# Edge counts of a graph layer by windows of 14 rows and 9 source blocks, five chunks to a group

## The diff under test

Windows have 14 rows (90 windows, 30 full rounds instead of 27 with a short last one), sources are cut into 9 blocks of 139, so that 126 partitions and 139 columns of a bank are used; a group is five chunks. The window of a destination is found by a multiplication and a shift in place of a shift. ScalarE does the takes of a round ahead of its casts and sums, and the low splits are set one round later. VectorE reads a window's range with a plain register load. The stored log counts have 1260 rows, and the last tile's loads and stores cover 98 rows in place of 128. The warm-up has 23 matmuls of 278 columns for 20 of 314.

```diff
-J = 6
+J = 5
-WIN = 16
+WIN = 14
+BLK = 9
+KEYS = WIN * BLK
 NW = (N + WIN - 1) // WIN
 KW = 3
-ROUNDS = (NW + KW - 1) // KW
-LAST_KW = NP // WIN - (ROUNDS - 1) * KW
-BLK = P // WIN
+ROUNDS = NW // KW
 SB = (N + BLK - 1) // BLK
-WARM = 20
+WARM = 23
-LO_AT = [-1] * HIS + [at + 1 for at in HI_AT[HIS:]]
+LO_AT = [-1] * HIS + [at + 1 + (at >= 0) for at in HI_AT[HIS:]]
...
-PICKS_AT, SUMS_AT, MEAN_AT, SQUARES_AT, VAR_AT, SCALE_AT, RELU_AT, BACK_AT = 3, 5, 10, 11, 15, 18, 19, ...
+PICKS_AT, SUMS_AT, MEAN_AT, SQUARES_AT, VAR_AT, SCALE_AT, RELU_AT, BACK_AT = 3, 6, 11, 12, 17, 20, 21, ...
...
@@ def scalar(act):
+            take(WORK[0][0])
             split_hi(HIS - 1)
-            for item in WORK[0]:
+            for item in WORK[0][1:]:
                 take(item)
...
-                nc.scalar.activation(logs[r % LOG_SLOTS][:, 0:kw, :].rearrange("p k c -> p (k c)"),
-                                     wbank[r % 2][:, 0:kw * SB], ACT.Ln, bias=tiny[:, :], scale=COUNT_SCALE
+                nc.scalar.activation(logs[r % LOG_SLOTS][0:KEYS, :, :].rearrange("p k c -> p (k c)"),
+                                     wbank[r % 2][0:KEYS, 0:KW * SB], ACT.Ln, bias=tiny[0:KEYS, :], scale=COUNT_SCALE
                                      ).then_inc(logs_done, 1)
-                for n, at in enumerate(HI_AT):
-                    if at == r:
-                        split_hi(n)
-                (sum_of_x and sum_of_squares of this round)
...
                 for item in WORK[r + 1]:
                     take(item)
+                for n, at in enumerate(HI_AT):
+                    if at == r:
+                        split_hi(n)
+                (sum_of_x and sum_of_squares of this round)
@@ def vector(dve):
-            step(nc.vector.tensor_scalar(dw_i[:, :], dst_i[:, :], WIN.bit_length() - 1, None, ALU.arith_shift_right))
+            step(nc.vector.tensor_copy(dwf[:, :], dst_i[:, :]))
+            step(nc.vector.tensor_scalar(dw_i[:, :], dwf[:, :], float(WIN_MUL), None, ALU.mult))
+            step(nc.vector.tensor_scalar(dw_i[:, :], dw_i[:, :], BLK_SHIFT, None, ALU.arith_shift_right))
...
-                both = dve.value_load(win_range[0:1, 0, w:w + 1], min_val=1, max_val=CH * PACK - 1)
+                dve.reg_load(packed_reg, win_range[0:1, 0, w:w + 1])
+                both = dve.snap(packed_reg, min_val=1, max_val=CH * PACK - 1)
@@ def tensor(pe):
-                            last = nc.tensor.matmul(bank[:, k * SB:(k + 1) * SB], hot[:, slot, j, 0, 0:P],
+                            last = nc.tensor.matmul(bank[0:KEYS, k * SB:(k + 1) * SB], hot[:, slot, j, 0, 0:KEYS],
                                                     hot[:, slot, j, 1, 0:SB], start=False, stop=False,
                                                     skip_group_check=True)
```

More of the change, by code:

```diff
@@ L35 @@
 WIN_SLOTS = SLOTS + 2
-WIN = 16
+WIN = 14
+BLK = 9
+KEYS = WIN * BLK
 NW = (N + WIN - 1) // WIN
 KW = 3
-ROUNDS = (NW + KW - 1) // KW
-LAST_KW = NP // WIN - (ROUNDS - 1) * KW
-assert 1 <= LAST_KW <= KW
+ROUNDS = NW // KW
+assert NW % KW == 0 and KEYS <= P
 LOG_SLOTS = 4
-BLK = P // WIN
 SB = (N + BLK - 1) // BLK
@@ L49 @@
 BLK_MUL = (1 << BLK_SHIFT) // SB + 1
+WIN_MUL = (1 << BLK_SHIFT) // WIN + 1
+assert all((n * WIN_MUL) >> BLK_SHIFT == n // WIN for n in range(N)) and N * WIN_MUL < 1 << 24
 assert all((n * BLK_MUL) >> BLK_SHIFT == n // SB for n in range(N)) and N * BLK_MUL < 1 << 24
-PACK = 64
+PACK = 128
 assert CH // J < PACK and CH * PACK < 1 << 24
@@ L162 @@
     LO_AT[_n] = max(LO_AT[_n], LO_AT[_n - 1] + (LOADS[_n][0] != KM))
-PICKS_AT, SUMS_AT, MEAN_AT, SQUARES_AT, VAR_AT, SCALE_AT, RELU_AT, BACK_AT = 3, 5, 10, 11, 15, 18, 19, AT[("B", H - 2, KT - 1)] + 1
+PICKS_AT, SUMS_AT, MEAN_AT, SQUARES_AT, VAR_AT, SCALE_AT, RELU_AT, BACK_AT = 3, 6, 11, 12, 17, 20, 21, AT[("B", H - 2, KT - 1)] + 1
 M0_AT = AT[("M", H - 1, KT - 1)] + 1
@@ L272, in store_logs @@
                 sp.wait_ge(logs_done, r + 1)
-                kw = KW if r < ROUNDS - 1 else LAST_KW
-                rows = dram["L"][r * KW * WIN:(r * KW + kw) * WIN, :].rearrange("(k d) (a c) -> (d a) k c", k=kw, a=BLK)
-                sp.dma_start(rows, logs[r % LOG_SLOTS][:, 0:kw, :]).then_inc(logs_stored[r % LOG_SLOTS], 16)
+                rows = dram["L"][r * KW * WIN:(r + 1) * KW * WIN, :].rearrange("(k d) (a c) -> (d a) k c", k=KW, a=BLK)
+                sp.dma_start(rows, logs[r % LOG_SLOTS][0:KEYS, :, :]).then_inc(logs_stored[r % LOG_SLOTS], 16)
             def load_part(n, k):
@@ L355, in gpsimd @@
             for w in range(WIN_SLOTS):
-                iota(win_iota[:, w, 0, 0:P], [[1, P]], w * P).then_inc(win_keys, 1)
+                iota(win_iota[:, w, 0, 0:KEYS], [[1, KEYS]], w * KEYS).then_inc(win_keys, 1)
             pool.wait_ge(vals_done, 1)
@@ L362, in gpsimd @@
                 pool.wait_ge(win_done, (w - WIN_SLOTS) // KW + 1)
-                iota(win_iota[:, w % WIN_SLOTS, 0, 0:P], [[1, P]], w * P).then_inc(win_keys, 1)
+                iota(win_iota[:, w % WIN_SLOTS, 0, 0:KEYS], [[1, KEYS]], w * KEYS).then_inc(win_keys, 1)
         def scalar(act):
@@ L475, in scalar @@
                     take(item)
+                for n, at in enumerate(HI_AT):
+                    if at == r:
+                        split_hi(n)
+                for t in range(NT):
+                    if r == SUMS_AT + t // 3:
+                        sum_of_x(t)
+                    if r == SQUARES_AT + t // 3:
+                        sum_of_squares(t)
         def vector(dve):
@@ L593, in vector @@
             chunk_reg = dve.alloc_register("dve_chunk")
+            packed_reg = dve.alloc_register("dve_packed")
             def one_hots(w):
-                both = dve.value_load(win_range[0:1, 0, w:w + 1], min_val=1, max_val=CH * PACK - 1)
+                dve.reg_load(packed_reg, win_range[0:1, 0, w:w + 1])
+                both = dve.snap(packed_reg, min_val=1, max_val=CH * PACK - 1)
                 dve.reg_mov(chunk_reg, both // PACK)
@@ L627, in vector @@
             for r in range(ROUNDS):
-                for w in range(KW * r, min(KW * r + KW, NW)):
+                for w in range(KW * r, KW * r + KW):
                     one_hots(w)
@@ L790, in open_bank @@
             def open_bank(r):
-                width = 2 if r < ROUNDS - 1 else LAST_KW * SB
-                return nc.tensor.matmul(wbank[r % 2][:, 0:width], zero16[:, 0:P], zero16[:, 0:width], start=True,
+                return nc.tensor.matmul(wbank[r % 2][:, 0:2], zero16[:, 0:P], zero16[:, 0:2], start=True,
                                         stop=False, skip_group_check=True)
@@ L798, in tensor @@
                 bank = wbank[r % 2]
-                for w in range(KW * r, min(KW * r + KW, NW)):
-                    k = w - KW * r
+                for k in range(KW):
+                    w = KW * r + k
                     groups = pe.value_load(win_range[0:1, 1, w:w + 1], min_val=1, max_val=CH // J)
@@ L944, in sync, with load_logs @@
             sp.dma_start(beta[:, :], io["beta"].partition_broadcast(P)).then_inc(row_in, 16)
-            def load_logs(t, n):
+            def load_logs(t, n, rows=P):
                 sp.wait_ge(logs_used, n + 1)
-                sp.dma_start(logs[:, :], dram["L"][bass.ds(t * P, P), 0:N]).then_inc(logs_in, 16)
+                sp.dma_start(logs[0:rows, :], dram["L"][bass.ds(t * P, rows), 0:N]).then_inc(logs_in, 16)
             def to_columns(n, a):
@@ L969, in sync @@
                 sp.wait_ge(logs_masked, t + 1)
-                sp.dma_start(dram["L"][t * P:(t + 1) * P, 0:N], logs[:, :]).then_inc(logs_back, 16)
+                sp.dma_start(dram["L"][t * P:t * P + rows_of(t), 0:N], logs[0:rows_of(t), :]).then_inc(logs_back, 16)
                 sp.wait_ge(logs_back, 16 * (t + 1))
                 if t + 1 < NT:
-                    load_logs(t + 1, t + 1)
+                    load_logs(t + 1, t + 1, rows_of(t + 1))
                 to_columns(t, t % 2)
@@ L986, in sync @@
                 n = NT * h + NT - 2
-                load_logs(NT - 1, n + 1)
+                load_logs(NT - 1, n + 1, LAST)
                 to_columns(n, 0)
@@ L1454, in mask @@
                 dve.wait_ge(logs_in, 16 * t + 16)
-                nc.vector.scalar_tensor_tensor(out=logs[:, :], in0=logs[:, :], scalar=NONE_SCALE, in1=logs[:, :],
+                p = rows_of(t)
+                nc.vector.scalar_tensor_tensor(out=logs[0:p, :], in0=logs[0:p, :], scalar=NONE_SCALE, in1=logs[0:p, :],
                                                op0=ALU.mult, op1=ALU.min).then_inc(logs_masked, 1)
@@ L1683, in build @@
             "A": r32("A_all", [H, P, KT, D]),
-            "L": r32("log_counts", [NP, BLK * SB]),
+            "L": r32("log_counts", [NW * WIN, BLK * SB]),
         }
```

## The computation

```python
q = (x @ Wq + bq).reshape(n, H, OUT_DIM)
k = (x @ Wk + bk).reshape(n, H, OUT_DIM)
v = (x @ Wv + bv).reshape(n, H, OUT_DIM)
alpha = jnp.einsum('ehc,ehc->eh', q[dst], k[src]) / np.sqrt(OUT_DIM)
amax = jax.ops.segment_max(alpha, dst, num_segments=n)
ex = jnp.exp(alpha - amax[dst])
denom = jax.ops.segment_sum(ex, dst, num_segments=n)
attn = ex / denom[dst]
msg = attn[:, :, None] * v[src]
agg = jax.ops.segment_sum(msg, dst, num_segments=n).reshape(n, HC)
x_attn = agg + x @ Wskip + bskip
x_lin = x_attn @ Wlin + blin
h = x_lin + x_attn[:, :OUT_DIM]
# layer norm of h with gamma and beta, added to x
```

## Baseline

| | |
|---|---|
| time, median of 3 | 990.52 us (990.42 to 992.2) |
| the profiled execution's own time | 991.36 us |
| its span in the trace | 989.6 us |
[...]
| TensorE (PE) busy | 978.7 us, 99% |
| TensorE weight loads (PEld) busy | 816.2 us, 82% |
| VectorE (DVE) busy | 617.0 us, 62% |
| ScalarE (ACT) busy | 326.7 us, 33% |
| GpSimd (POOL) busy | 86.6 us, 9% |
| count matmuls | 474 of 157 columns, last one at 176.3 us |
| VectorE's comparisons | 79, 1141 ns each |

### Its profile

How to read it: one execution, slowest core, us unless ns; L and a number is a source line. 1 busy time by engine, 2 the same in 40 slices (tenths; PEclk the granted TensorE clock), 3 DMA queues, 4 the chain that set the end, 5 groups by cost and what they waited for, 6 DMA issues and landing times.

```text
span 989.6 us, 14619 instructions
## 1 busy us (share of the span) xinstructions
PE 978.7 (99%) x5017; PEld 816.2 (82%) x5017; DVE 617.0 (62%) x910; ACT 326.7 (33%) x475; POOL 86.6 (9%) x147
## 2 busy tenths in 40 slices
PE   9999999999999999999999999999999999999997
PEld 6888888888788888788888888888888888888886
DVE  6998988346466666573455656545555662566766
ACT  5455765223122222232222223222222332323342
POOL 3001110005000000010000001011000000050240
PEclk9999999999999999999999999999999999999999
DMA  9796743321244444331333234133233300523334
GB/s 317 245 335 193 239 151 122 112 98 67 86 147 141 137 150 157 112 111 53 96 105 105 84 101 153 42 90 102 86 85 99 105 0 0 180 81 105 105 99 136
DMA packets 79171, 122.03 MB, mean 123 GB/s; under 512 B 8416, under 2 KB 59866, under 8 KB 74519
## 3 DMA queue, kind: packets, MB, share of 16 engines
q1 hardware_dynamic: 54246, 98.20, 30.8%
q10 hardware_dynamic: 23184, 13.38, 5.0%
q0 software_dynamic: 1696, 9.90, 2.9%
HBM read 71.45 MB, written 23.78 MB: 96 GB/s over the span
## 4 chain that ended last, share of the span: by engine, by line
PE 95%; ACT 1%; DMA 1%; DVE 1%; SPq 1%; issue 1%; DVEq 0%; ACTq 0%
PE wps L89 17%; PE wps L90 17%; PE wps L91 17%; PE sps L90 9%; PE sps L91 9%; PE sps L89 9%; PE wbank L807 3%; PE prod L89 3%; PE prod L90 2%; PE prod L91 2%; PE bps L89 1%; PE bps L91 1%; PE bps L90 1%; DMA raw<-in_Wl 1%; PE sps L1149 0%
## 5 line engine op out<-in xcount | busy, mean ns | idle before, releaser
L90 PE MATMUL sps<-hT_lo,qt_hi 128*128 128x512 f32 (+1 forms) x480 | 168.7, 351 | 0.0
L91 PE MATMUL sps<-hT_hi,qt_lo 128*128 128x512 f32 (+1 forms) x480 | 168.4, 351 | 0.0
L89 PE MATMUL sps<-hT_hi,qt_hi 128*128 128x512 f32 (+1 forms) x480 | 168.1, 350 | 0.0
L89 PE MATMUL wps<-g_hi,pt_hi 128*128 128x512 f32 (+1 forms) x400 | 156.3, 391 | 0.9 <-DVE pt_lo L1331 0.9
L90 PE MATMUL wps<-g_lo,pt_hi 128*128 128x512 f32 (+1 forms) x400 | 156.2, 390 | 0.0
L91 PE MATMUL wps<-g_hi,pt_lo 128*128 128x512 f32 (+1 forms) x400 | 155.8, 389 | 0.0
L1303 DVE CUSTOM_DVE_ANT_0 sps<-sps,logs_in 128x1250 f32<-128x1250 f32 x40 | 58.7, 1468 | 110.4 <-PE sps L91 96.0
L1196 ACT CAST pt_hi<-by_col 128x768 fp32r<-128x768 f32 x80 | 57.8, 728 | 179.8 <-DMA by_col<-blocks 151.7
L1315 DVE STREAM_TRANSPOSE blocks<-probs 128x768 f32<-128x768 f32 x80 | 101.5, 1299 | 18.0 <-ACT probs L1181 18.0
L1331 DVE TENSOR_TENSOR pt_lo<-by_col,pt_hi 128x768 fp32r<-128x768 f32 x80 | 67.0, 838 | 72.6 <-ACT pt_hi L1196 72.0
L89 PEld LDWEIGHTS sps<-hT_hi,qt_hi 128*128 128x128 f32 x480 | 90.6, 189 | 14.1
(11 more groups left out here) (242 smaller groups left out, 1448.5 us busy)
## 6 DMA issues: line engine op xcount, KB each, us to landing
logs_in<-log_counts SPq DMA_DIRECT2D x40, 625.0 KB, 3.9
by_col<-blocks SPq DMA_DIRECT2D x80, 96.0 KB, 2.4
by_col<-blocks ACTq DMA_DIRECT2D x80, 96.0 KB, 2.7
log_counts<-logs_in SPq DMA_DIRECT2D x10, 625.0 KB, 3.1
log_counts<-log_round SPq DMA_DIRECT2D x26, 235.5 KB, 4.2
by_col<-blocks SPq DMA_DIRECT2D x80, 64.0 KB, 2.3
by_col<-blocks ACTq DMA_DIRECT2D x80, 64.0 KB, 2.3
raw<-in_Wv SPq DMA_DIRECT2D x4, 1024.0 KB, 9.0
```

The source lines that it names most:

```text
L89: nc.tensor.matmul(out, l_hi, r_hi, start=start, stop=False, skip_group_check=True)
L90: nc.tensor.matmul(out, l_hi, r_lo, start=False, stop=False, skip_group_check=True)
L91: return nc.tensor.matmul(out, l_lo, r_hi, start=False, stop=stop, skip_group_check=True)
```

## Measured

About level: a run takes 0.32% more time than it did.

The kernel after the change takes 994.37 us (median of 11, 992.17 to 996.88) against 991.13 us (median of 11, 989.75 to 992.2) for the kernel before: a ratio of 1.0032, 95% interval 1.0024 to 1.004. The forecast was 986.3. The profiled execution of the kernel after took 993.19 us, with a span of 991.4 us. So the two traces differ by 1.8 us, less than the 3.2 us of the medians: the executions after spread further (mean granted clock 0.993 to 0.999 of full speed; in the profiled executions 0.999 before and 0.997 after).

What follows compares the result with a forecast made beforehand. TensorE was taken to bound the kernel. From 990.5 us, less 4.1 for count matmuls, plus 0.4 for three more rounds, less 0.5 for takes first and a cheaper register load: 986.3 us, range 983.5 to 990.3.

Steps and rivals of the forecast that it cites:

- TensorE bounds the kernel: Whole kernel: TensorE is busy 978.7 of 989.6 us, so only its own instructions and few gaps can move the end.
- A count matmul of 139 columns would cost 61 to 62 ns: Count stage: 474 matmuls at 69 ns become 450 at 62 ns; with 0.9 us for second groups, that saves 4.1 us.
- three more rounds: Count stage: the three additional rounds give back 0.4 us of the saving.
- Weight loads of 126 columns: TensorE's count matmuls: loads may lose the quick 98 ns, but slow loads overlap, as 189 ns loads 110 ns apart show.
- The strongest rival: Count matmuls: slow load and matmul in series, 450 at 62 + 40 ns, about 1004 us; chance 0.1.
- A second group costs 0.3 us: Count windows on TensorE: each window needing a second group adds 0.3 us; say three of them, 0.9 us.
- TensorE's pauses were read as small and as ScalarE's: Count stage: TensorE's visible waits are on ScalarE's casts and takes, only 0.7 and 0.4 us.
- The takes first: ScalarE's takes ahead of its casts and sums, with a cheaper register load, may give 0.5 us.
- VectorE's comparisons would take 79 us: VectorE, off the path: comparisons shrink from 1141 to about 850 ns, some 93 groups, 79 us for 90.

## Afterwards

### Why the kernel got slower, and why the prediction was wrong

The main cause is two stalls of TensorE that stand in nearly the same place of the count stage, near 110 to 119 us, either of which keeps the kernel slower. The first: with five chunks to a group, one window of 90 needs a second group, and that group must use the buffer slot of its first. VectorE, mostly a round or two ahead, had to wait until TensorE came to that window; TensorE then stood still for 1.10 and 1.52 us and ran at the lower clock for about 3.4 us (granted 0.57 from 114 to 118 us). The second: ScalarE does two casts and three sums of squares (of the layer norm) in one round, and the small matmul with which TensorE opens the next bank, the opener, waits for the logarithm behind them.

| second group | last squares | time | ratio to the kernel before |
|---|---|---|---|
| there | in place | 994.37 us | 1.0032 |
| left out | in place | 995.22 us | 1.0028 |
| there | a round later | 993.2 us | 1.0038 |
| left out | a round later | 990.05 us | 0.9992 |

Where the second group is left out, that window's sixth chunk is missing from the counts. Taking one stall away gives nothing clear of the noise; taking both away gives 4.3 us and brings the kernel back to the time of before. The gain that was forecast came only when TensorE's own register loads and loops, which fetch and count each window's groups, were taken out as well: 986.46 us.

Point by point:

- *TensorE bounds the kernel, so its own instructions and gaps set the end.* Right. The difference is found on TensorE: in the traces the count stage takes 2.4 us more, starts 0.95 us earlier, and what lies behind it takes 0.4 us more.
- *A count matmul of 139 columns would cost 61 to 62 ns, and the shorter and fewer ones save 4.1 us, less 0.4 us for three more rounds.* Right: 61 ns, and at undisturbed distances the stage falls from 132.0 to 127.6 us, 4.4 us less. The sum has a slip of its own: 474 x 69 ns is 32.7 us and not 32.9, so its terms give 3.9 us.
- *Weight loads of 126 columns may lose their speed but would stay overlapped.* Right: 136 ns for 98, matmuls still 61 ns apart. That 126 columns would lose it was the author's estimate: the 133 ns beside the 98 were those of 110 f32 columns, so number and type differed at once. The strongest rival, load and matmul in series at 1004 us, did not come; its 40 ns a matmul were an estimate too, and the 38 ns by which the load grew did not show in the distance of starts.
- *A second group costs 0.3 us, and there would be about three.* This is the step that failed. There was one, and with ScalarE's stall out of the way it cost 3 to 5 us. It was priced as five matmuls more; its price is the way through one slot (wait for TensorE, 0.89 us of comparison, both sequencers without a lead: TensorE's own, held by a register load of 1.29 us, was ready 0.1 us after the comparison) and the clock behind it. With a second window made to run two groups the kernel took 999.6 us, 4 to 5 us more, of which 3.7 us stand at that window in the trace.
- *TensorE's pauses were read as small and as ScalarE's (0.7 and 0.4 us), so nothing was set aside for others.* This failed too. TensorE reads each window's number of groups into a register, at the median 310 ns, at most 1294 ns in the profile after, and runs a loop over it. Pauses inside the count rounds without a second group rose from 0.7 to 3.1 us; 0.8 us of that are three pauses just ahead of an opener, and such ones stay without loads and loops. The kernel with one group to every window and the squares moved took 990.05 us with loads and loops and 986.46 us without. That a window of five matmuls of 61 ns (0.3 us) hides less of them than one of six of 68 ns (0.4 us) is the likely reason for the rise, but is argued and not shown: the kernel before was not run without them, and how much of the 3.6 us it already paid was not measured.
- *The takes first might give 0.5 us.* With ScalarE's old order in the changed kernel the time was 996.4 us instead of 994.37, so the order seems to help, by 2 us at the medians, though the intervals overlap. What it does not mend is where ScalarE's burst falls. In the kernel before the same two casts and three squares had a logarithm behind them that TensorE wanted 7.5 us after the opener ahead of it; in the changed rounds it wants it 4.6 us after. With one group to every window and the squares left in place, TensorE waited 1.84 us for that logarithm, and the kernel took 995.22 us. Nothing was set aside for this wait either.
- *VectorE's comparisons would take 79 us.* 77.4 us (883 ns each, where 850 were forecast; they overlap a little), and off the path except where the second group put it there.

The sum of the forecast, 986.3 us, is what the kernel takes (986.46) once the second group, the burst on ScalarE and TensorE's register loads and loops are all gone: the work was priced rightly, the three waits were left out. That the two agree to 0.2 us is luck in part, since that kernel also saves loads and loops that the kernel before pays, and leaves a chunk out.

### What to carry to other kernels

When a loop with a count from data runs one turn for nearly all items, price the item that takes two turns by its buffer: if the second turn reuses the first's slot, producer and consumer run in series there, and the lead of both is lost (here waits of 1.10 and 1.52 us, and 3 to 5 us of time). Before a group is made smaller, set the per-group fixed work of the sequencer (register load, loop, waits) beside the matmul time that is to hide it (here 0.31 us for the load alone, at the median, beside 0.3 us of matmuls). And where removing a stall changes nothing, look what stands right behind it, and take both away, before dropping the theory.

### What the runs showed of the hardware

A register load from SBUF took 0.31 us at the median here, and at times up to 1.29 us. In the profile after (duration min/median/max in ns, for VectorE's and for TensorE's sequencer):

```profile
L600 DVEq TENSOR_LOAD <-win_range x90: 297/308/1210, 31.8 to 171.3; - x90
L805 PEldq TENSOR_LOAD <-win_range x90: 296/310/1294, 34.9 to 175.9; - x90
```

Both maxima fall at 111 to 112 us, where the DMA share was 0.97; that the transfers made them long was not shown.

Behind short pauses of TensorE the granted clock fell at the places below; near 76 us that cost more than the pauses themselves. Neither wait in the round with two groups is longer than 1.52 us, yet after 5 us in which TensorE was busy for 2.38 us, eight wide matmuls started 0.43 instead of 0.23 us apart, 1.6 us in all (granted clock 0.57 from 114 to 118 us). In the kernel with one group to every window and the squares moved, pauses of 0.36 and 0.95 us near 76 us were followed by twelve wide matmuls about 0.43 us apart (granted clock 0.53 from 78 to 84.5 us), 2.5 us lost for 1.3 us of pauses. In the kernel with one group alone, a pause of 1.14 us in the same round was followed by such a stretch too (granted clock 0.50 from 79 to 82 us); after a pause of 0.80 us in that round of the kernel after there was none:

```profile
79.00:82.00 3.00, 3.00 (x9) 2.52 (x9) 2.79 (x4) 2.64 (x5) 0.00 (x0) 0.50 0.96 229
```
